# Attention with a mixture of experts: keys of a batch in one load, values as three neighbouring rows for each partition

## The edit

Keys of every batch but the first come in one load, with one semaphore. The context rows are dealt to partitions three at a time: partition p of the value tile has rows 3p, 3p+1 and 3p+2, which lie one behind the other in memory. 112 partitions are one load, 8 more a second, and the one row that is left (361 = 3 x 120 + 1) a third; one semaphore counts all three. The columns of the turned keys are put in the same order on the host (all rows 3p, then 3p+1, then 3p+2), so the tiles of the attention product have 121, 120 and 120 rows, where they had 128, 128 and 105.

```diff
-    KV_T = [(a, min(P, KV - a)) for a in range(0, KV, P)]
+    KV_S = -(-KV // P)
+    WHOLE = KV // KV_S
+    KV_T = [(a * WHOLE + min(a, KV % KV_S), WHOLE + (a < KV % KV_S)) for a in range(KV_S)]
...
+        VALUE_PARTS = ((0, WHOLE // 16 * 16), (WHOLE // 16 * 16, WHOLE))
+        LOADS = len(VALUE_PARTS) + 1
...
             def load_keys(b):
+                if b > 0:
+                    sp.dma_start(kT[b % 2][:, :, :], ctx_cols[b, :, :, :]).then_inc(s_kT[b % 2], 16)
+                    return
                 for h in range(2):
                     ks = slice(h * KD // 2, (h + 1) * KD // 2)
-                    sp.dma_start(kT[b % 2][:, ks, :], ctx_cols[b, :, ks, :]).then_inc(s_kT[b % 2][h], 16)
+                    sp.dma_start(kT[0][:, ks, :], ctx_cols[0, :, ks, :]).then_inc(s_kT0[h], 16)
...
             def scores(b):
                 pe.wait_ge(s_qTe, 2 * b + 2)
+                if b > 0:
+                    pe.wait_ge(s_kT[b % 2], 16 * ((b + 1) // 2))
                 for k in range(KD):
-                    if k % (KD // 2) == 0:
-                        pe.wait_ge(s_kT[b % 2][k // (KD // 2)], 16 * (b // 2 + 1))
+                    if b == 0 and k % (KD // 2) == 0:
+                        pe.wait_ge(s_kT0[k // (KD // 2)], 16)
...
-                    if i in (0, LAST):
-                        pe.wait_ge(s_ctx[b % 2][a // LAST], 16 * (b // 2 + 1))
+                    if i == 0:
+                        pe.wait_ge(s_ctx[b % 2], 16 * LOADS * (b // 2 + 1))
...
             def evacuate_probs(b):
                 act.wait_ge(s_pT, b + 1)
+                rows = KV_T[0][1]
+                nc.scalar.activation(probsT[0:rows, 0, :], probsT_ps[0:rows, 0:Q], ACT.Copy)
                 rows = KV_T[LAST][1]
-                nc.scalar.activation(probsT[:, 0:LAST, :].rearrange("p a q -> p (a q)"), probsT_ps[:, 0:LAST * Q],
-                                     ACT.Copy)
-                nc.scalar.activation(probsT[0:rows, LAST, :], probsT_ps[0:rows, LAST * Q:(LAST + 1) * Q], ACT.Copy
-                                     ).then_inc(s_pTe, 1)
+                nc.scalar.activation(probsT[0:rows, 1:, :].rearrange("p a q -> p (a q)"),
+                                     probsT_ps[0:rows, Q:(LAST + 1) * Q], ACT.Copy).then_inc(s_pTe, 1)
...
             def load_values(b):
-                first, rows = KV_T[LAST]
-                act.dma_start(ctx_t[b % 2][:, 0:LAST, :], ctx_rows[b, 0:first, :].rearrange("(a p) d -> p a d", p=P)
-                             ).then_inc(s_ctx[b % 2][0], 16)
-                act.dma_start(ctx_t[b % 2][0:rows, LAST, :], ctx_rows[b, first:KV, :]).then_inc(s_ctx[b % 2][1], 16)
+                for first, end in VALUE_PARTS:
+                    act.dma_start(ctx_t[b % 2][first:end, :, :],
+                                  ctx_rows[b, KV_S * first:KV_S * end, :].rearrange("(p a) d -> p a d", a=KV_S)
+                                  ).then_inc(s_ctx[b % 2], 16)
+                left = KV % KV_S
+                act.dma_start(ctx_t[b % 2][WHOLE:WHOLE + 1, 0:left, :], ctx_rows[b, KV_S * WHOLE:KV, :].unsqueeze(0)
+                              ).then_inc(s_ctx[b % 2], 16)
...
         if name == "ctx_4096":
             b, kv, d = a.shape
+            step = -(-kv // P)
+            a = np.concatenate([a[:, j::step] for j in range(step)], axis=1)
```

More of the change, by code:

```diff
@@ L193, in gated_block @@
         s_x = [sem(f"x_loaded{b}") for b in range(1, B)]
-        s_kT = [[sem(f"kT_loaded{p}{h}") for h in range(2)] for p in range(2)]
-        s_ctx = [[sem(f"ctx_loaded{p}{h}") for h in range(2)] for p in range(2)]
+        s_kT0 = [sem(f"kT0_loaded{h}") for h in range(2)]
+        s_kT = [sem(f"kT_loaded{p}") for p in range(2)]
+        s_ctx = [sem(f"ctx_loaded{p}") for p in range(2)]
         s_raw = [[sem(f"raw_loaded{p}_{k}") for k in range(KD)] for p in range(2)]
```

## The computation

```python
x = x + tanh(g_xattn[0]) * xattn(layernorm(x), ctx_4096)   # softmax(q @ ctx^T) @ ctx, fp32
x = x + tanh(g_ffn[0]) * ffn(layernorm(x), W_gate, b_gate, W_e, b_e)
# x [8, 100, 1024], ctx_4096 [8, 361, 1024], W_e [8, 1024, 1024]
# ffn: top-2 of x @ W_gate + b_gate; mean of relu(x @ W_e[e] + b_e[e]) over the two
```

## Where the time went without the edit

| what | value |
|---|---|
| median time of three runs | 349.82 us |
| the profiled execution, its time / its span | 346.68 us / 344.9 us |
| TensorE busy | 315.8 us (92%) |
| VectorE busy / ScalarE busy | 203.4 us (59%) / 122.9 us (36%) |
| bytes moved by DMA / mean rate | 90.57 MB / 263 GB/s |
| key loads | 16 of 722 KB, median 18.7 us from issue to landing |
| value loads | 8 of 1024 KB, 13.4 us; 8 of 420 KB, 16.5 us |
| TensorE's waits for keys | 3.3 us in 3 times, the longest 2.0 us |

### Profiler output for the unedited kernel

One profiled execution on the slowest core, in us unless ns is written; L12 is line 12 of the kernel. 1 busy time (PEld: TensorE's weight loads), 2 busy tenths in 40 slices (PEclk: granted clock), 3 DMA queues, 4 the chain that ended last, 5 costly groups with the idle time before them and its releaser, 6 DMA issues.

```text
span 344.9 us, 4282 instructions
## 1 busy us (share of the span) xinstructions
PE 315.8 (92%) x1488; PEld 230.5 (67%) x1488; DVE 203.4 (59%) x434; ACT 122.9 (36%) x165; POOL 78.6 (23%) x97
## 2 busy tenths in 40 slices
PE   0987999989999999969999999999999999999960
PEld 0543466554654578748888788888888888888850
DVE  2218358574868886895466885755276575753220
ACT  2223444444445539012444545415032551431000
POOL 6002022110213210313422331530121333111130
PEclk9999999999999999999999999999999999999996
DMA  7999999999979796127999999898459989644152
GB/s 251 315 280 328 349 339 387 399 324 391 375 285 339 254 395 229 54 70 168 403 312 395 356 357 349 237 371 291 63 162 343 284 218 383 202 61 63 12 81 30
DMA packets 24333, 90.57 MB, mean 263 GB/s; under 512 B 2898, under 2 KB 2898, under 8 KB 24302
## 3 DMA queue, kind: packets, MB, share of 16 engines
q1 hardware_dynamic: 13662, 52.86, 42.6%
q0 software_dynamic: 7504, 25.47, 27.7%
q10 hardware_dynamic: 3136, 11.83, 9.9%
HBM read 73.63 MB, written 16.52 MB: 261 GB/s over the span
## 4 chain that ended last, share of the span: by engine, by line
PE 61%; DMA 22%; DVE 9%; issue 2%; ACT 2%; POOL 1%; SPq 1%; DVEq 0%
PE ps L442 43%; DMA raw<-in_L_ffn_W_e 16%; PE ps L350 6%; DMA kT<-in_ctx_cols 5%; PE ps L375 5%; PE ps L425 3%; DVE wl L871 3%; PE ps L396 2%; DVE stats L728 1%; PE ps L387 1%; DVE xl L875 1%; ACT wh L622 1%; DMA x_all<-in_x 1%; PE ps L341 1%; DVE x_all L779 1%
## 5 line engine op out<-in xcount | busy, mean ns | idle before, releaser
L871 DVE TENSOR_TENSOR wl<-raw,wh 128x1024 fp32r<-128x1024 f32 x64 | 75.7, 1219 | 17.3 <-ACT wh L622 17.2
L442 PE MATMUL ps<-wh,xh 128*128 128x512 f32 x256 | 83.1, 401 | 1.3 <-DVE xl L875 1.3
L442 PE MATMUL ps<-wl,xh 128*128 128x512 f32 x256 | 80.7, 394 | 1.9 <-DVE wl L871 1.9
L442 PE MATMUL ps<-wh,xl 128*128 128x512 f32 x256 | 80.2, 393 | 0.0
L622 ACT ACTIVATE wh<-raw 128x1024 fp32r<-128x1024 f32 x64 | 64.0, 1052 | 29.5 <-DMA raw<-in_L_ffn_W_e 27.6
L442 PEld LDWEIGHTS ps<-wl,xh 128*128 128x128 f32 x256 | 47.8, 188 | 13.4 <-DVE wl L871 2.8
L442 PEld LDWEIGHTS ps<-wh,xl 128*128 128x128 f32 x256 | 48.0, 188 | 10.7
L1054 POOL DMA_INDIRECT out_rows<-y,dst_token x15 | 29.7, 1978 | 108.1 <-DVE y L885 99.2
L442 PEld LDWEIGHTS ps<-wh,xh 128*128 128x128 f32 x256 | 46.3, 188 | 10.9 <-DVE xl L875 2.2
L625 ACT ACTIVATE xh<-ps 128x1024 fp32r<-128x1024 f32 x16 | 16.3, 1022 | 88.4 <-PE ps L425 88.4
L350 PE MATMUL ps<-kT,qT 128*100 128x361 f32 x128 | 43.0, 487 | 4.2 <-DMA kT<-in_ctx_cols 3.3
(11 more groups left out here) (122 smaller groups left out, 242.8 us busy)
## 6 DMA issues: line engine op xcount, KB each, us to landing
raw<-in_L_ffn_W_e SPq DMA_DIRECT2D x64, 512.0 KB, 9.5
kT<-in_ctx_cols SPq DMA_DIRECT2D x16, 722.0 KB, 18.7
ctx<-in_ctx ACTq DMA_DIRECT2D x8, 1024.0 KB, 13.4
bias<-in_L_ffn_b_e SPq DMA_DIRECT2D x8, 512.0 KB, 12.1
ctx<-in_ctx ACTq DMA_DIRECT2D x8, 420.0 KB, 16.5
out_rows<-x_all POOLq DMA_DIRECT2D x8, 400.0 KB, 8.6
hn_rows<-hn POOLq DMA_DIRECT2D x8, 400.0 KB, 8.5
x_all<-in_x SPq DMA_DIRECT2D x7, 400.0 KB
```

Of the source, the lines that this page charges most:

```text
L442: mm = nc.tensor.matmul(into[:, n * HB:(n + 1) * HB], rows[:, k, :], weights[:, k, n * HB:(n + 1) * HB], start=(k == 0 and c == first), st ...
L871: nc.vector.tensor_tensor(wl[e % 2][:, k, :], raw[e % 2][:, k, :], wh[e % 2][:, k, :], ALU.subtract).then_inc(s_wl, 1)
```

## Forecast, written ahead of the run

The prediction took TensorE, almost without a gap, and the full DMA engines to bound the attention stage. Its terms, +2.5 - 1 - 0.5 = +1 us, gave 350.8 us, 8 times in 10 between 346.5 and 354.5 us.

## On the chip

Slower: a run takes 5.4% more time than it did.

The kernel after takes 369.50 us (median of 10 runs, 365.87 to 374.94), the one before 349.88 us (10 runs): a ratio of 1.054, 95% interval 1.049 to 1.059. The change costs about 20 us. The profiled execution after took 367.71 us, its span 365.7 us, 20.8 more than before.

A forecast was written before the change was run, and what follows sets the result against it.

The forecast's parts named there:

- if the DMA rate stays: Attention stage: at an unchanged DMA rate, joined key loads land when their last byte was needed before, 36.16 and 76.91 us.
- credit of 1 us for longer runs for each partition: Attention stage loads: longer runs save the DMA engines some per cent of an 18 us landing, estimated at 1 us.
- B1: Follow-up theory, no chance given: value loads not over 128 partitions are slow because of where engines write; 361 to 369 us.
- TensorE and the DMA engines both full, nothing in the matmuls changes: Attention stage, 60:80 us: TensorE busy 19.07 of 20 us at DMA share 0.97; matmuls keep widths and counts.
- Whole keys in place of halves, +2.5 us: Third and sixth batches' scores: first eight matmuls (2.65 us) can't run ahead; losses don't add, about 2.5 us late at 80 us.
- its way to slower, 355 us: Shared DMA engines: values' threefold longer packets crowd out keys, both losses add to about 5 us; slower by over 1%: 0.25.
- A third issue, 0.4 to 0.5 us of ScalarE a batch: ScalarE's value loads: a third issue costs 0.4 to 0.5 us a batch, counted 0 because ScalarE isn't the limit.
- The idle time behind the attention swallows 0.5 us: TensorE in 140:160 us: its 2.9 us idle may swallow part of the delay, say 0.5 us.

## Afterwards

### Why the prediction was wrong

The forecast was 350.8 us (346.5 to 354.5), within 1% the likeliest; measured were 369.50 against 349.88 us, a ratio of 1.054, or some 20 us where the forecast's sum had 1 us.

**The main cause.** The step that failed is the condition "if the DMA rate stays", with its credit of 1 us for longer runs for each partition. In the attention stage the DMA engines are full, and the rate fell: from 364 to 304 GB/s between 36 and 100 us, at a DMA share of 0.97 and 0.99. The cause is that the values no longer come in loads over 128 partitions but in loads over 112, 8 and 1. With one load over all 128 partitions in their place, and all else as after the change, the kernel took 351.65 us at 381 GB/s; with that same load cut into 112 and 16 partitions, the same bytes to the same places, 371.56 us at 297 GB/s. In a kernel of loads alone, run once, six batches' values landed in 25.1 us over 128 partitions (375 GB/s), in 43.0 us over 112, 8 and 1 (207 GB/s), in 45.1 us over 112 and 16 and in 46.4 us over 64 and 64. The number of loads is not the cause: the values' tiles as before the change are two loads for each batch as well, and ran at 325 GB/s there. The forecast priced longer packets and a third issue; for the values' loads going over other numbers of partitions it had no term.

Why such loads are slow no run shows. B1's reason, where the engines write, was the author's estimate. The runs show the rates alone: 375 GB/s over 128 partitions, 209 over 112 and 16, 204 over 64 and 64. None of them tells the writing side from the reading side, since a load over other partitions reads other addresses too.

**Where the 20 us show.** Loads came late: the median of a batch's keys was 25.1 us from issue to landing, where a half took 18.7. The gate weights landed after 17.1 us in place of 7.3, which held ScalarE's first exponentials and then TensorE for 6.4 us; the second batch's scores began 8.5 us late. This first wait goes with the packets' length as well: with the packets at their old lengths and the partitions as after the change, the gate weights landed after 8.7 us, but the waits for keys grew to 12.4 us and the kernel took 364.11 us. Keys, and a chunk of weights issued behind them that landed 34.6 us later, held the fifth and the sixth batch, and the eighth began 20.5 us late. After such waits TensorE's clock was lower in places (0.83 granted from 60 to 80 us, before 1.00), and its busy time rose by 7.7 us, which is part of the 20.8 us of the span and taken as a consequence of the waits, by the author's estimate; the other 13.1 us are idle time.

**TensorE and the DMA engines both full, nothing in the matmuls changes.** Right: the attention product's matmuls take 42.8 us in both profiles. But on a stage where the DMA engines have no slack (a share of 0.97), the rate of the loads was the number to ask for.

**Whole keys in place of halves, +2.5 us.** Not borne out as a cost of its own. With whole keys and the values over 128 partitions TensorE had no wait for keys at all, where it had 3.3 us before. That was at 381 GB/s, above the 364 of before; what whole keys cost at the old rate no run shows. The waits for keys after the change (5.3 us in five batches) go with the lower DMA rate, since that kernel without them differs only in the values' loads.

**Longer packets.** The forecast credited them with 1 us, and its way to slower, 355 us, had the long packets of the values crowd out the keys. The direction of that way was right, and its cause at most a small part. With the packets cut to their old lengths, and the partitions as after the change, the kernel still took 364.11 us; cutting the values' packets alone gave 363.22, the keys' alone 367.32. About one per cent may be theirs when the partitions are the wrong ones. Over 128 partitions, in the kernel of loads alone, 12 KB packets ran at 375 GB/s, faster than the tiles of the kernel before: 27.3 us for those, 25.1 us for the long packets with 6% more bytes. The credit for longer runs is real but small: the most frequent time of a 12 KB packet there was 0.460 us, that of a 4 KB packet 0.159 us, three of which make 0.477 us.

**A third issue, 0.4 to 0.5 us of ScalarE a batch.** Ten times too much: the two issues took 0.90 us a batch by their medians, the three take 0.95 us. It was rightly counted as nothing.

**The idle time behind the attention swallows 0.5 us.** It swallowed nothing: 2.9 us idle before, 3.0 after, moved by 20 us, since what TensorE waits for there, VectorE's split weights, had moved as well.

**What stays open.** The kernel with the values over 128 partitions is still 1.2% (0.3 to 2.0) above the one before. Its trace shows TensorE held for 3.8 us by the first exponentials, again behind the gate weights, which land after 13.3 us there; from then on its batches run 3.3 to 5.9 us behind those of the kernel before. As told above, the gate weights landed after 8.7 us when both tiles' packets had their old lengths, so the long packets are the likely reason, but no run has the short packets together with 128 partitions.

### What to carry to other kernels

Where the DMA engines bound a stage, look at the partitions of a load before its packets or its number: here one load over all 128 partitions, with unneeded rows on the last ones, ran at 375 GB/s in a kernel of loads alone, and the same bytes cut at partition 112 at 209. A number of partitions that 16 divides (112, 64 or 16) is not enough, as the 371.56 us of the kernel cut at 112 and the 204 GB/s of the loads over 64 and 64 show. And a DMA share near 1 tells that the engines are taken, not that they move much (0.97 from 60 to 80 us stood beside 360 GB/s before and beside 303 after): read the GB/s beside it.

### What the runs showed of the hardware that was not expected

In the kernel of loads alone, the loads over 112 or 64 partitions kept the DMA engines as busy (share 0.90 to 0.95) as that over 128 (0.90) at about 55% of its rate, so that the busy share doesn't show the loss. They slowed a stream of keys on another queue as well: 9.4 MB of values over 128 partitions with 8.9 MB of keys took 45.9 us, cut at 112 they took 76.2 us, 30 us more, where the cut costs 20 us without the keys (45.1 against 25.1). A packet of keys took 0.43 us beside the first and 0.71 us beside the second (medians).

The tiles of the kernel before ran at 8.87 MB / 27.3 us = 325 GB/s, under the 375 of the load over 128 partitions. If their two tiles of 128 rows (6.29 MB) ran at 375 GB/s, that is for 16.8 us, the 2.58 MB of the tile of 105 rows took the other 10.5 us, 246 GB/s by this estimate. So that tile was probably a slow load already, if less so than the loads over 112, 8 and 1 partitions at 207. It was not tried alone.
